# Area attention: two areas in one value matrix, score columns ordered head, area half, key

## The edit

The values are copied once instead of twice, ordered by area half (v_areas). One transpose then takes two areas, and gives a matrix of 128 rows (two areas' keys) by 64 channels: two transposes for a tile instead of four. The score matmuls write their columns in the order head, area half, key, so that a transposed block of probabilities has one head's keys of two areas on its 128 rows. A value product multiplies it with one head's values of two areas (18 columns, with zeros and ones as before). The matrices va become a ring of four tiles instead of eight, in memory of their own, cleared by GpSimd before the second block's normalisation instead of after the second block's last product.

```diff
@@ tiles
+VA = 4
+        va = sb("va", VA * 576).rearrange("p (t c b h s e) -> p t c b h s e", t=VA, c=2, b=2, h=HEADS, s=2, e=9)
-        va = take(NT * 144).rearrange("p (t b h e) -> p t b h e", t=NT, b=2, h=HEADS, e=9)
-        v_twice = take(8 * 2 * AP_).rearrange("p (t r m) -> p t r m", t=8, r=2)
+        v_areas = take(4 * HW).rearrange("p (t c n) -> p t c n", t=4, c=2)
@@ TensorE, value transposes
-                pe.wait_ge(v3_ready, t // 2 + 1)
-                pe.wait_ge(twice_ready, 2 * (t + 1))
+                pe.wait_ge(areas_ready, t + 1)
                 n = claim(pe, ("va", t), va_ready, 2 * t + 2, kind)
-                for a in range(AREA):
-                    last = tr(bank(n, a * 128, (a + 1) * 128), v_twice[:, (4 * t + a) % 8, :, :].rearrange("p r m -> p (r m)"),
-                              ident)
+                for c in range(2):
+                    last = tr(bank(n, c * 128, (c + 1) * 128), v_areas[:, t % 4, c, :], ident)
                 last.then_inc(va_mm, 1)
@@ TensorE, scores
-                            last = mm(bank(banks[r], a2 * 256, a2 * 256 + 256)[64 * c:64 * c + 64, :],
-                                      q3[rows, j % 2, a, :], km[rows, j % 2, a, :, :].rearrange("p h m -> p (h m)"),
+                            dst = bank(banks[r])[64 * c:64 * c + 64, :].rearrange("p (h s m) -> p h s m", h=HG, s=2)
+                            last = mm(dst[:, :, a2], q3[rows, j % 2, a, :], km[rows, j % 2, a, :, :],
                                       start=True, stop=True, tile_position=(32 * r, 64 * c))
@@ TensorE, value products
-                for a2 in range(2):
-                    for hp in range(2):
-                        h = 4 * hh + 2 * hp
-                        at = (2 * a2 + hp) * 128
-                        for c in range(2):
-                            half = slice(64 * c, 64 * c + 64)
-                            last = mm(dst[half, a2, 1 - b, h:h + 2, :].rearrange("p h e -> p (h e)"),
-                                      e3T[:, w % NE, at + 64 * c:at + 64 * c + 64],
-                                      va[:, 4 * t + 2 * a2 + c, 1 - b, h:h + 2, :].rearrange("p h e -> p (h e)"),
-                                      start=True, stop=True)
+                for h in range(HG):
+                    for c in range(2):
+                        half = slice(64 * c, 64 * c + 64)
+                        last = mm(dst[half, 1 - b, HG * hh + h].rearrange("p s e -> p (s e)"),
+                                  e3T[:, w % NE, h * 128 + 64 * c:h * 128 + 64 * c + 64],
+                                  va[:, t % VA, c, 1 - b, HG * hh + h].rearrange("p s e -> p (s e)"),
+                                  start=True, stop=True)
@@ VectorE, copies of the values
+                if t >= VA:
+                    dve.wait_ge(o_mm, 4 * (t - VA + 1))
-                src = bank(where[("va", t)]).rearrange("p (a g h d) -> p a g h d", a=AREA, g=8, h=2)
-                for hh in range(2):
-                    half = slice(64 * hh, 64 * hh + 64)
-                    dst = va[half, 4 * t:4 * t + 4, :, :, :].rearrange("p t b (g h) e -> p t (b g) h e", h=2)
-                    v.tensor_copy(dst[:, :, :, hh, 0:8], src[half, :, :, hh, :]).then_inc(va_ready, 1)
+                src = bank(where[("va", t)], 0, 256).rearrange("p (g d) -> p g d", d=HD)
+                for s in range(2):
+                    half = slice(64 * s, 64 * s + 64)
+                    dst = va[half, t % VA].rearrange("p c b h s e -> p (c b h) s e")
+                    v.tensor_copy(dst[:, :, s, 0:HD], src[half]).then_inc(va_ready, 1)
@@ VectorE, normalisation of the result (the order of the heads and areas in its views)
-                v.tensor_tensor(ob[:, t % 2, :, :].rearrange("p a (b h d) -> p (a b) h d", b=2, h=HEADS), src[:, :, :, 0:8],
-                                orec[:, t, :, :].unsqueeze(3).broadcast_to([P, 4, HEADS, HD]), ALU.mult)\
+                v.tensor_tensor(ob[:, t % 2, :, :].rearrange("p s (g d) -> p g s d", d=HD), src[:, :, :, 0:HD],
+                                orec[:, t, :, :].unsqueeze(3).broadcast_to([P, 2 * HEADS, 2, HD]), ALU.mult)\
@@ GpSimd, clearing
+            g_.memset(va.rearrange("p t c b h s e -> p (t c b h s e)"), 0.0).then_inc(zero3_ready, 1)
+            for hh in range(2):
+                ...
+                ones = va[half].rearrange("p t c b h s e -> p (t c b h) s e")
+                g_.memset(ones[:, :, hh, HD], 1.0).then_inc(zero3_ready, 1)
             gn_power(1, 0)
             gn_power(1, 1)
             gn_power(2, 0)
             gn_power(2, 1)
-            pool.wait_ge(y1out_mm, NP)
-            g_.memset(va.rearrange("p t b h e -> p (t b h e)"), 0.0).then_inc(zero3_ready, 1)
-
             gn_power(3, 0)
-            for hh in range(2):
-                ...
-                g_.memset(ones[:, :, hh, 8], 1.0).then_inc(zero3_ready, 1)
@@ GpSimd, copies of the values
-                    for r in range(2):
-                        g_.tensor_copy(v_twice[:, at:at + 4, r, :].rearrange("p t (y x) -> p t y x", y=4),
-                                       v_pad[:, t, 2:18, 2:18].rearrange("p (t y) x -> p t y x", t=4))\
-                            .then_inc(twice_ready, 1)
+                    g_.tensor_copy(v_areas[:, t % 4].rearrange("p c (s y x) -> p c s y x", s=2, y=4),
+                                   v_pad[:, t, 2:18, 2:18].rearrange("p (s c y) x -> p c s y x", s=2, c=2))\
+                        .then_inc(areas_ready, 1)
```

More of the change, by code:

```diff
@@ L208, in program @@
         smax = sb("smax", NT * HEADS).rearrange("p (t h) -> p t h", t=NT)
-        orec = sb("orec", NT * HEADS).rearrange("p (t g h) -> p t g h", t=NP, g=4)
+        orec = sb("orec", NT * HEADS).rearrange("p (t g s) -> p t g s", t=NP, g=2 * HEADS)
         AREA_COLS = 33300
@@ L293, in program @@
                  "amax_ready arec_ready att_ready cw_mm mix_ready y1out_mm  "
-                 "het_mm q3_mm q3_ready kv3_mm k3_ready km_ready kms_ready v3_ready twice_ready va_mm va_ready pe_mm acc_start acc_step "
+                 "het_mm q3_mm q3_ready kv3_mm k3_ready km_ready kms_ready v3_ready areas_ready va_mm va_ready pe_mm acc_start acc_step "
                  "s_mm smax_ready ssub_ready e3_ready e3T_mm e3T_ready o_mm orec_ready ob_ready oT_mm opp_ready "
@@ L304, in program @@
          amax_ready, arec_ready, att_ready, cw_mm, mix_ready, y1out_mm,
-         het_mm, q3_mm, q3_ready, kv3_mm, k3_ready, km_ready, kms_ready, v3_ready, twice_ready, va_mm, va_ready, pe_mm, acc_start, acc_step,
+         het_mm, q3_mm, q3_ready, kv3_mm, k3_ready, km_ready, kms_ready, v3_ready, areas_ready, va_mm, va_ready, pe_mm, acc_start, acc_step,
          s_mm, smax_ready, ssub_ready, e3_ready, e3T_mm, e3T_ready, o_mm, orec_ready, ob_ready, oT_mm, opp_ready,
@@ L715, in probs_T @@
                 n = claim(pe, ("e3T", w), e3T_ready, w + 1, "S" if w in (NT - 3, NT - 1) else "T")
-                for q in range(4):
-                    last = tr(bank(n, q * 128, (q + 1) * 128), e3[:, w % NE, q * 128:(q + 1) * 128], ident)
+                for h in range(HG):
+                    last = tr(bank(n, h * 128, (h + 1) * 128), e3[:, w % NE, h * 128:(h + 1) * 128], ident)
                 last.then_inc(e3T_mm, 1)
@@ L727, in values3 @@
                     claim(pe, ("o", t), ob_ready, t + 1, "o")
-                dst = bank(where[("o", t)])[:, 0:AREA * 72].rearrange("p (a b h e) -> p a b h e", a=2, b=2, h=HEADS)
-                for a2 in range(2):
-                    for hp in range(2):
-                        h = 4 * hh + 2 * hp
-                        at = (2 * a2 + hp) * 128
-                        for c in range(2):
-                            half = slice(64 * c, 64 * c + 64)
-                            last = mm(dst[half, a2, 1 - b, h:h + 2, :].rearrange("p h e -> p (h e)"),
-                                      e3T[:, w % NE, at + 64 * c:at + 64 * c + 64],
-                                      va[:, 4 * t + 2 * a2 + c, 1 - b, h:h + 2, :].rearrange("p h e -> p (h e)"),
-                                      start=True, stop=True)
+                dst = bank(where[("o", t)])[:, 0:AREA * 72].rearrange("p (b h s e) -> p b h s e", b=2, h=HEADS, s=2)
+                for h in range(HG):
+                    for c in range(2):
[4 more added lines that the diff above has]
+                                  start=True, stop=True)
                 last.then_inc(o_mm, 1)
@@ L1207, in normalise @@
                     dve.wait_ge(oT_mm, t - 1)
-                src = bank(where[("o", t)], 0, AREA * 72).rearrange("p (g h e) -> p g h e", g=4, h=HEADS)
-                v.reciprocal(orec[:, t, :, :], src[:, :, :, 8]).then_inc(orec_ready, 1)
+                src = bank(where[("o", t)], 0, AREA * 72).rearrange("p (g s e) -> p g s e", g=2 * HEADS, s=2)
+                v.reciprocal(orec[:, t, :, :], src[:, :, :, HD]).then_inc(orec_ready, 1)
                 dve.wait_ge(orec_ready, t + 1)
```

(40 more changed lines are left out.)

## The program it belongs to

```python
x = x + _L0_conv_ref(_gn(x), ...)     # dynamic convolutions
x = x + _L1_conv_ref(_gn(x), ...)     # linear attention, channel attention
x = x + _L2_conv_ref(_gn(x), ...)     # 3x3 and 1x1 convolution
x = x + _L3_conv_ref(_gn(x), ...)     # area attention, below

def _L3_conv_ref(x, ...):             # HEADS = 8, AREA = 4, hd = 8
    qk = _conv1x1_bn(x, w_qk, ...)
    vv = _conv1x1_bn(x, w_v, ...)
    pp = depthwise 5x5 convolution of vv, then its bn
    Ba, Na = (B * AREA, N // AREA)    # 64 areas of 64 pixels
    ...
    attn = jnp.einsum('bhdn,bhdm->bhnm', q, k) * hd ** (-0.5)
    attn = jax.nn.softmax(attn, axis=-1)
    o = jnp.einsum('bhdm,bhnm->bhdn', v, attn)
    ...
    return _conv1x1_bn(o + pp, w_proj, ...)
```

## Baseline

| | us |
|---|---|
| time, median of 3 runs | 277.26 |
| lowest, highest | 276.88, 278.17 |
| span of the profiled execution | 276.1 |
| TensorE matmuls busy | 219.0 (79%) |
| VectorE busy | 189.2 (69%) |
| ScalarE busy | 130.0 (47%) |
| GpSimd busy | 35.3 (13%) |
| value transposes (line 678), 32 | first at 169.9, last at 244.3 |

### One profiled run, no edit

The page is one execution under the profiler, slowest core; times in us unless marked ns, Lnnn a source line. Parts: engine busy times, 40 slices in busy tenths (PEclk is TensorE's granted clock), DMA queues, the critical chain, the costliest instruction groups (busy, mean ns, idle before and its releaser), DMA issues. The chain is left out here.

```text
span 276.1 us, 6285 instructions
## 1 busy us (share of the span) xinstructions
PE 219.0 (79%) x2424; PEld 138.4 (50%) x2424; DVE 189.2 (69%) x521; ACT 130.0 (47%) x326; POOL 35.3 (13%) x64
## 2 busy tenths in 40 slices
PE   0388898755599869988739995699889959998963
PEld 0246674424375646677516753345544634464641
DVE  2563433457689599198994866774868597779892
ACT  1025268822254467899700232466457355633510
POOL 1832000000100100000012440490020010000000
PEclk9997899997599999999977999789979999999985
DMA  6910000000000000000000005344024005400011
GB/s 226 419 45 2 1 0 4 0 0 2 0 0 0 4 0 0 2 1 5 1 0 2 2 2 119 71 102 93 5 71 110 15 0 118 113 22 23 2 28 48
DMA packets 8237, 11.46 MB, mean 42 GB/s; under 512 B 1552, under 2 KB 7824, under 8 KB 7952
## 3 DMA queue, kind: packets, MB, share of 16 engines
q1 hardware_dynamic: 8208, 11.07, 14.1%
HBM read 4.77 MB, written 1.05 MB: 21 GB/s over the span
## 5 line engine op out<-in xcount | busy, mean ns | idle before, releaser
L1456 ACT ACTIVATE region<-psum 128x512 f32<-128x512 f32 x32 | 19.0, 594 | 23.9 <-PE psum L717 23.6
L1192 DVE TENSOR_REDUCE smax<-psum 128x8 f32<-128x512 f32 x32 | 21.9, 684 | 11.2 <-PE psum L707 11.1
L1450 ACT ACTIVATE region<-region 128x512 f32<-128x512 f32 x32 | 20.1, 628 | 19.4 <-DVE region L1199 19.4
L1508 POOL TENSOR_TENSOR small<-small 128x4 f32<-128x4 f32 x8 | 8.1, 1018 | 150.6 <-DVE small L837 150.6
L717 PEld LDWEIGHTS psum<-const,region 128*128 128x128 f32 x128 | 14.3, 145 | 19.4 <-issue 10.2
L689 PE MATMUL psum<-region,w 128*32 128x512 f32 x160 | 23.0, 648 | 1.1 <-ACT v_pad L1435 1.0
L1199 DVE TENSOR_TENSOR region<-psum,smax 128x512 f32<-128x512 f32 x32 | 22.0, 688 | 0.6
L717 PE MATMUL psum<-const,region 128*128 128x128 f32 x128 | 21.1, 289 | 1.5 <-ACT region L1456 1.5
L735 PE MATMUL psum<-region 128*64 128x18 f32 x512 | 20.5, 214 | 0.0
L735 PEld LDWEIGHTS psum<-region 128*64 128x64 f32 x512 | 17.4, 137 | 5.2 <-issue 5.2
L641 PE MATMUL psum<-xn_pad,weight 64*64 64x256 f32 x288 | 17.9, 385 | 0.0
(11 more groups left out here) (171 smaller groups left out, 468.6 us busy)
## 6 DMA issues: line engine op xcount, KB each, us to landing
region<-v_pad SPq DMA_DIRECT2D x64, 80.0 KB, 2.1
weight<-weight_in SPq DMA_DIRECT2D x1, 1568.0 KB, 10.9
const<-const_in SPq DMA_DIRECT2D x1, 1042.0 KB, 7.6
X<-x SPq DMA_DIRECT2D x4, 256.0 KB, 4.4
out<-xn_pad SPq DMA_DIRECT2D x16, 64.0 KB, 2.0
weight<-weight_in SPq DMA_DIRECT2D x1, 918.0 KB, 5.1
const<-const_in SPq DMA_DIRECT2D x1, 64.0 KB, 3.3
param<-param_in SPq DMA_DIRECT2D x1, 43.0 KB, 2.5
```

Of the source, the lines that this page charges most:

```text
L1192: v.tensor_reduce(smax[:, w, :], src, X_AXIS, ALU.max).then_inc(smax_ready, 1)
L1450: a.activation(e3[:, u % NE, :], s_sub[:, u % NE, :], ACT.Exp, scale=HD ** -0.5).then_inc(e3_ready, 1)
L1456: a.activation(e3T[:, u % NE, :], bank(where[("e3T", u)]), ACT.Copy).then_inc(e3T_ready, 1)
```

## A guess before measuring

In the attention stage the limit was taken to alternate between TensorE and VectorE. Six tiles at 0.29 us give 1.8 us, the moved clearing and fewer GpSimd copies nothing: 277.26 - 1.8 = 275.5 us, range 274.2 to 277.0.

## On the chip

New time over old: 0.9856, so faster.

The changed kernel took 274.28 us, the median of 4 runs (271.49 to 277.29), against 277.40 us for the kernel before beside it; the ratio is 0.9856, interval 0.9809 to 0.9903. That is 277.4 x 0.0144 = 4.0 us less (2.7 to 5.3), where 1.8 us was forecast. A second measurement of the same kernel gave 273.70 us (6 runs) against 278.02 us (23 runs), ratio 0.984 (0.9798 to 0.9881), which is 4.4 us less.

The account below looks back on a forecast made before the run.

Parts of the forecast that it names:

- 1.8 us was forecast: Attention stage: tiles 2 to 7 each give back about 0.29 us; six times 0.29 is 1.8 us.
- The price of a transpose: Attention, TensorE's queue: four value transposes hold it 0.59 us; removing two gives back about 0.29 us a tile.
- The tiles that count: Attention: tiles 2 to 7 give 0.29 us each; tiles 0 and 1 nothing, as the second transpose group waits for VectorE.
- The missing term: TensorE's granted clock in the attention, 1.00 and 0.96 in two stretches; no gain from it in the sum.
- a way to lose: Attention: TensorE idles longer, its clock halves, 3 us of matmuls take twice as long, 278.5 us; slower had 0.09.
- The clearing: GpSimd's large clearing, beside four VectorE normalisations of 4.69 us, moves early and halves; counted as nothing, as TensorE works without break.
- The start of the attention: First tiles, 0 and 1: no gain, as the second transpose group waits 3.19 us for VectorE, whose order of work stays.

## Looking back

### Why the forecast had the direction and not the size

**The main cause.** The change made the kernel 4.0 us faster (ratio 0.9856 to a kernel of 277.40 us), and 4.4 us in a second measurement. About 3 us of it come from halving the value transposes: with four of them put back, all else as changed, the kernel took 276.69 us against 273.70. The traces show this as 2.9 us between the third and the last copy of transposed probabilities, where 80.3 us became 77.4, through two effects. The transposes themselves are worth 1.3 us there: 78.7 us with four and 77.4 with two, both at the full granted clock of TensorE. And a stretch of half clock (a granted clock of 0.50), which costs 1.5 us, was there in all four executions traced with four transposes and in one of four with two. The remaining 1 us or so goes with the matrices va in memory of their own and cleared early: alone in the kernel before, these gave a ratio of 0.994 (0.9904 to 0.9976).

**The price of a transpose was too high.** The forecast halved the 0.59 us that four transposes hold TensorE's queue, to 0.29 us a tile. Two hold it for 0.37 and one for 0.26 us: each transpose taken away gives 0.11 us, and some 0.15 us of a group stay. So six tiles give 6 x 0.22 = 1.3 us instead of 1.8, and the traces at equal clock show just that 1.3 us. This error ran against the other one: the transposes gave less than forecast, the kernel more.

**The tiles that count were right.** The forecast counted tiles 2 to 7 and gave nothing for 0 and 1. In two traces at the full clock, one with two and one with four transposes, ScalarE's copies move apart by 0.2 us at each tile from the third on, and not before. At the start TensorE's wait for VectorE grew from 3.19 to 3.41 us and so took up what the first group gave back.

**The missing term is the clock.** This is the step that failed. The forecast put the granted clock at nothing in its sum and named it only as a way to lose: less work, more idling, lower clock. In the traces it went the other way, 1.5 us in three of four executions traced. That filling the idle time keeps this stretch away, and that it is worth 1.5 us, is shown: with four transposes and harmless transposes of a constant in the idle time of the pairs of tiles, the clock there stayed at 1.00, 80.3 us became 78.7, and the ratio to the kernel before fell from 0.9964 to 0.986. None of the five executions traced with such filling has the stretch, against five of the eight without it and with two or four transposes. The idle time alone doesn't settle it: 1.86 us busy out of 3.50 were followed by half clock in the kernel before, and at the same place, with the same 1.86 us, by the full clock in an execution of the changed one. The Trainium skill says in "TensorE: Matmul & The Clock Gate", section "Part 1: The HAM clock gate", that the gate goes by how busy the engine has lately been and that what it goes by doesn't begin anew with a kernel; the traces agree, in that these equal idle times had different clocks behind them. Why two transposes make the stretch rarer is not shown, and eight traces don't exclude chance for the odds; the times speak for it, as the same filling gave the kernel with four transposes about 3 us (ratio 0.9964 without it, 0.986 with it) and the changed kernel nothing (0.984 without, 0.9843 with it).

**The clearing was not quite free.** The forecast counted nothing for it. The large clearing held VectorE up by 3.3 us (four normalisations in 4.69 us, and in 1.38 without it) and cost nothing on the path, as counted: TensorE had work of its own, and the time from the start of that work to the third pair of the sums that close the third block stayed (11.64 and 11.63 us). Writing the ones after it cost 0.17 us ahead of the first scores. Put back late and as long as before, the clearing gave 274.62 us, too near the changed kernel's 273.70 to tell the two apart.

**The start of the attention** gave 0.7 us in the traces of the two kernels themselves (21.9 and 21.8 us before, 21.1 after, from the third block's sums to the third copy of transposed probabilities). The forecast had nothing there. The ones account for 0.17 us of it. The other 0.5 to 0.6 us is half clock that in the kernel before lasted into the products with the keys and the scores, 3.69 us where the same products take 3.12 at the full clock. The kernel before with va in memory of its own and cleared early, which still has four transposes, shows 21.1 us too; so the value transposes are not what ended this half clock sooner, and why it ended sooner stays open.

**The time before was a median of three.** The forecast started from 277.26 us. Three later groups of 23, 17 and 11 runs of the kernel before had medians of 278.02, 277.57 and 277.39 us, with single runs from 275.45 to 281.31. A range of 2.8 us was narrower than the spread of single runs of the kernel itself; this explains little of the miss, as the ratio is taken against runs beside it.

### What to carry to other kernels

Price what remains of a group from the group's start to the next group's start, and don't halve it: a part of it stays. In a stage where TensorE idles beside another engine, the granted clock is a term of the sum with a price of its own (here 1.5 us each time), and it can go either way. Compare windows of two traces at the same place of the program, not at the same time: 1.1 us of shift is enough to make equal idle times look different. Where executions differ by several us, compare traces by stages between operations that no version changes; two equal times hid a difference of 2.9 us in the stage that was changed.

### What the runs showed of the hardware that was not expected

- A GpSimd memset of 3.9 us made four VectorE normalisations beside it last 4.69 us instead of 1.38, as if VectorE had stood still for most of it. The Trainium skill says in "Trainium Architecture — The Big Picture", section "What this means for kernel authors", that these two engines share a port that one of them locks; the trace agrees. GpSimd's copies of 0.4 us showed no such effect: four operations of VectorE beside them took 2.95 us with four copies and 2.97 with two.
- Stages repeat to 0.02 us where the granted clock is the same (77.4 us in seven executions with two transposes), while whole runs of one kernel differ by 6 us.
- With the start of the attention filled, so that its clock stayed at 1.00, that stage took the same 21.1 us as at 0.66 and 0.83; in the kernel before it took 21.9 us at 0.67. It counts which products the half clock falls on, and not the mean of the stretch.
